# Non-local attention block on one core: plain float32 scores in two row tiles, second product ten chunks behind, turns unrolled

**Profiler page.** How to read it: one execution, slowest core, us unless ns; L and a number is a source line. 1 busy time by engine, 2 the same in 40 slices (tenths; PEclk the granted TensorE clock), 3 DMA queues, 4 the chain that set the end, 5 groups by cost and what they waited for, 6 DMA issues and landing times.

```text
span 2583.8 us, 34252 instructions
## 1 busy us (share of the span) xinstructions
PE 2548.4 (99%) x10692; PEld 1298.5 (50%) x10692; DVE 2086.9 (81%) x2687; ACT 1493.8 (58%) x2660; POOL 185.0 (7%) x122
## 2 busy tenths in 40 slices
PE   6999999999999999999999999999999999999998
PEld 3555555555555555555545555555555555555553
DVE  6888788888887788888978888887888888877875
ACT  4655555555555555555565555555555555555553
POOL 2100000000000000000130000000000000000000
PEclk9999999999999999999999999999999999999999
DMA  2000000000000000000130000000000000000001
GB/s 53 4 6 3 3 3 3 6 3 3 3 6 3 3 3 6 3 3 11 48 94 10 4 3 3 6 3 3 3 6 3 3 3 5 4 3 3 0 0 37
DMA packets 16301, 24.21 MB, mean 9 GB/s; under 512 B 3136, under 2 KB 9280, under 8 KB 16272
## 3 DMA queue, kind: packets, MB, share of 16 engines
q1 hardware_dynamic: 15504, 22.43, 3.2%
q10 hardware_dynamic: 624, 1.18, 0.2%
q0 software_dynamic: 144, 0.25, 0.0%
HBM read 19.12 MB, written 4.72 MB: 9 GB/s over the span
## 4 chain that ended last, share of the span: by engine, by line
PE 96%; DVE 2%; ACT 1%; issue 0%; DMA 0%; POOL 0%; SPq 0%; ACTq 0%; POOLq 0%
PE ring L395 48%; PE zbank L411 45%; PE zbank L423 1%; DVE neg_max L660 1%; PE zbank L431 1%; PE ring L375 1%; ACT probs L536 0%; DMA acc<-x 0%; DVE x_parts L625 0%; ACT x_whole L501 0%; POOL x_parts L819 0%; DVE bn L709 0%; DVE g_chunk L592 0%; PE zbank L441 0%; DVE y L585 0%
## 5 line engine op out<-in xcount | busy, mean ns | idle before, releaser
L536 ACT ACTIVATE probs<-ring,neg_max 128x1024 f32<-128x1024 f32 x1296 | 1429.9, 1111 | 1029.9 <-PE zbank L411 1004.3
L660 DVE TENSOR_REDUCE neg_max<-ring 128x1 f32<-128x1024 f32 x1296 | 1505.2, 1216 | 112.0 <-PE ring L395 107.6
L411 PE MATMUL zbank<-probs,v_scaled 128*64 128x512 f32 x5184 | 1207.5, 601 | 3.2 <-DVE v_scaled L695 3.2
L395 PE MATMUL ring<-x_parts,y_high 128*128 128x512 f32 x2592 | 866.9, 415 | 7.3 <-ACT probs L536 5.0
L395 PE MATMUL ring<-x_parts,y_low 128*128 128x512 f32 x2592 | 807.8, 393 | 0.0
L411 PEld LDWEIGHTS zbank<-probs,v_scaled 128*64 128x64 f32 x5184 | 334.5, 136 | 656.2 <-issue 635.9
L395 PEld LDWEIGHTS ring<-x_parts,y_high 128*128 128x128 f32 x2592 | 430.9, 188 | 398.2 <-ACT probs L536 342.6
L395 PEld LDWEIGHTS ring<-x_parts,y_low 128*128 128x128 f32 x2592 | 486.6, 188 | 112.5
L655 DVE TENSOR_TENSOR acc<-zbank,acc 128x512 f32<-128x512 f32 x414 | 285.6, 690 | 316.1 <-PE zbank L411 314.6
L837 POOL TENSOR_TENSOR v_scaled<-v,factor 128x384 f32<-128x384 f32 x96 | 139.7, 1476 | 2242.3 <-DVE factor L698 2242.3
L536 ACT ACTIVATION_READ_ACCUMULATOR probs<-ring,neg_max 128x1 f32 x1296 | 257.3, 199 | 0.0
(11 more groups left out here) (64 smaller groups left out, 312.9 us busy)
## 6 DMA issues: line engine op xcount, KB each, us to landing
x_group<-x SPq DMA_DIRECT2D x96, 96.0 KB, 2.4
g_chunk<-x SPq DMA_DIRECT2D x36, 128.0 KB, 2.7
out<-acc SPq DMA_DIRECT2D x36, 128.0 KB, 2.3
acc<-x SPq DMA_DIRECT2D x18, 128.0 KB, 2.7
acc<-x ACTq DMA_DIRECT2D x3, 384.0 KB, 8.3
acc<-x SPq DMA_DIRECT2D x3, 384.0 KB, 10.4
wide_weights_sb<-wide_weights POOLq DMA_DIRECT2D x1, 129.5 KB, 8.0
theta_half<-theta_T POOLq DMA_DIRECT2D x2, 32.0 KB, 8.0
```

Source lines behind the costliest of these rows:

```text
L395: last = nc.tensor.matmul(ring[:, place, h * HALF:(h + 1) * HALF], part[:, rep % 2, b, :], x_parts[:, n0:n0 + HALF], start=(part is y_high ...
L411: last = nc.tensor.matmul(zbank[h * C:(h + 1) * C, z_bank(rep, ("z", j)), :], v_scaled[:, j, b, :], probs[:, G * j + b, h * HALF:(h + 1) * ...
L536: nc.scalar.activation(probs[:, k, :], ring[:, place, :], ACT.Exp, bias=neg_max[:, rep % 2, k:k + 1], accum_out=chunk_sum[:, k:k + 1]).the ...
L660: nc.vector.tensor_reduce(neg_max[:, rep % 2, k:k + 1], ring[:, ring_place(rep, ("s", k)), :], AX.X, ALU.max, negate=True).then_inc(max_ta ...
```

**Timings so far.**

- time, median of 3 runs: 2584.35 us (2584.16 to 2585.5)
- profiled execution: span: 2583.8 us
- TensorE matmul busy: 2548.4 us, 99%
- VectorE busy: 2086.9 us, 81%
- ScalarE busy: 1493.8 us, 58%
- GpSimd busy: 185.0 us, 7%
- granted TensorE clock, mean: 0.999

**Reference program.**

```
def _L0_conv_ref(frame, theta_w, theta_b, phi_w, phi_b, W_w, W_b):
    x = conv1x1(frame, theta_w, theta_b).reshape(B, Cc, N).transpose(0, 2, 1)
    y = conv1x1(frame, phi_w, phi_b).reshape(B, Cc, N)
    scores = jnp.einsum('bnc,bcm->bnm', x, y)
    attn = jax.nn.softmax(scores, axis=1)
    z = jnp.einsum('bnm,bmc->bnc', attn, x)
    z = z.transpose(0, 2, 1).reshape(B, Cc, H, Wd)
    return conv1x1(z, W_w, W_b)

# _gn: group norm over 32 groups of 2 channels
x = x + _L0_conv_ref(_gn(x), theta_w, theta_b, phi_w, phi_b, W_w, W_b)
```

**Patch.**

- Scores: plain float32, without high and low parts. The two halves of a chunk lie on partitions 0 to 63 and 64 to 127 (`g`), and each is multiplied with the 64 rows of `y` that lie on the same partitions: two row tiles of 64x128, each into its own half of a ring slot.
- theta is folded into phi: `A_T` is made once from both weights, so that the scores are `y` times the normalised input `g` itself, and the stage that made x from `g` (`x_chunk`, `copy_x`, `round_x`, `split_x`) is gone. GpSimd normalises the chunks of `g` and the column groups.
- `probs` has twelve chunk slots. The second product of a chunk comes ten chunks after its scores, and its addition to `acc` eleven.
- The y and v of the next turn are made in ring slot 0, between the matmuls of the second product at chunk 5.
- All of `v_scaled` is made by GpSimd, in three pieces; before, VectorE made the first.
- All 48 turns are written out; before, two turns stood in a loop.

```diff
+SLOTS = 12
+Z_LAG = 10
+ADD_LAG = Z_LAG + 1
+PREPARE = 5
-        probs = sb("probs", [P, UNITS, CHUNK])
-        x_parts = sb("x_parts", [P, N], F32R)
+        probs = sb("probs", [P, SLOTS, G, CHUNK])
+        g = sb("g", [P, NCH, HALF])
...
+        def turns(turn):
+            for t in range(TG + 1):
+                turn(t)
...
         @block.tensor
-                for part in (y_high, y_low):
-                    for h in range(2):
-                        n0 = j * CHUNK + h * HALF
-                        last = nc.tensor.matmul(ring[:, place, h * HALF:(h + 1) * HALF],
-                                                part[:, rep % 2, b, :], x_parts[:, n0:n0 + HALF],
-                                                start=(part is y_high), stop=(part is y_low))
-                last.then_inc(scores_made, 1)
+            def scores(t, k):
+                j, b = k // G, k % G
+                if UNITS * t + k >= RING:
+                    pe.wait_ge(probs_made, UNITS * t + k - RING + 1)
...
+                for r in range(2):
+                    rows = slice(r * C, (r + 1) * C)
+                    last = nc.tensor.matmul(ring[:, b, r * HALF:(r + 1) * HALF], y[rows, t % 2, b, :], g[rows, j, :],
+                                            start=True, stop=True)
+                last.then_inc(scores_made, 1)
+
+            def second_product(t, j, between):
+                c = NCH * t + j - Z_LAG
+                group, at = place(c)
+                if at in v_piece_at:
+                    pe.wait_ge(v_made, len(V_PIECES) * group + v_piece_at[at] + 1)
+                if c >= 2 and t < TG:
+                    pe.wait_ge(added, c - 1)
...
+                for b in range(G):
+                    for h in range(2):
+                        last = nc.tensor.matmul(
+                            z_place(c)[h * C:(h + 1) * C, :], v_scaled[:, group % 2, at, b, :],
+                            probs[:, c % SLOTS, b, h * HALF:(h + 1) * HALF], start=(b == 0), stop=(b == G - 1))
+                    if b == 0:
+                        between()
+                last.then_inc(z_done, 1)
+
+            def make_yv(t):
...
+                lower, upper = x_group[0:C, parity, :], x_group[C:P, parity, :]
+                for b in range(G):
+                    for half in range(2):
+                        m0 = b * P + half * C
+                        last_v = nc.tensor.matmul(ring[half * C:(half + 1) * C, 0, b * C:(b + 1) * C],
+                                                  lower[:, m0:m0 + C], WX_T[0:C, :], start=True, stop=True)
+                        if b == 0:
+                            last_y = nc.tensor.matmul(ring[half * C:(half + 1) * C, 0, HALF:HALF + GM],
+                                                      A_T[C:P, :], upper, start=True, stop=True)
...
+            def turn(t):
+                for j in range(NCH):
+                    if t < TG:
+                        for k in range(G * j, G * j + G):
+                            scores(t, k)
...
+                    if NCH * t + j >= Z_LAG:
+                        second_product(t, j, between)
...
         @block.scalar
+                for j in range(NCH):
+                    if NCH * t + j >= SLOTS:
+                        act.wait_ge(z_done, NCH * t + j - SLOTS + 1)
+                    for b in range(G):
+                        k = G * j + b
+                        act.wait_ge(max_taken, UNITS * t + k + 1)
+                        nc.scalar.activation(probs[:, (NCH * t + j) % SLOTS, b, :], ring[:, b, :], ACT.Exp,
+                                             bias=neg_max[:, t % 2, k:k + 1],
+                                             accum_out=chunk_sum[:, t % 2, k:k + 1]).then_inc(probs_made, 1)
...
         @block.vector
+            def turn(t):
                 for j in range(NCH):
+                    if NCH * t + j >= ADD_LAG:
+                        add_z(t, j)
...
+                    for k in range(G * j, G * j + G):
+                        take_max(t, k)
+                        if k == 0 and t:
+                            join_sums(t - 1, (t - 1) % 2)
+                    if j == NCH - 1:
+                        join_maxima(t)
+                    if j == PREPARE and t < TG - 1:
+                        take_yv(t)
...
         @block.gpsimd
+            def turn(t):
+                if t:
+                    parity = (t - 1) % 2
+                    pool.wait_ge(factor_made, t)
...
+                    for j0, j1 in V_PIECES:
+                        nc.gpsimd.tensor_tensor(
+                            v_scaled[:, parity, j0:j1, :, :],
+                            v[:, parity, :, :].unsqueeze(1).to_broadcast([P, j1 - j0, G, C]),
+                            factor[:, j0:j1, :].unsqueeze(3).to_broadcast([P, j1 - j0, G, C]),
+                            ALU.mult).then_inc(v_made, 1)
+                if t < TG - 1:
+                    normalise_group(t)
```

More of the change, by code:

```diff
@@ L51, in attention_kernel @@
     SWAP = GROUPS - 1
-    assert C * 2 == P and N % CHUNK == 0 and N % GM == 0 and GROUPS % 2 == 0 and B == 2
+    LAST = TG * NCH - 1
+    TAIL = TG * NCH - Z_LAG
+    assert C * 2 == P and N % CHUNK == 0 and N % GM == 0 and B == 2
+    assert UNITS % RING == 0
     with ExitStack() as ctx:
@@ L105, in attention_kernel @@
         spread = sb("spread", [P, 1])
-        second = sb("second", [P, 1])
+        second = sb("second", [P, B])
         variance = sb("variance", [P, 1])
@@ L116, in attention_kernel @@
         zbank = ctx.enter_context(nc.psum_tensor("zbank", [P, 2, HALF], F32))
-        z_wide = zbank[:, :, :].rearrange("p k n -> p (k n)")
         weights_loaded = sem("weights_loaded")
         x0_loaded = [sem(f"x0_loaded{k}") for k in range(NCH // LOAD)]
+        x_group_loaded = [sem(f"x_group_loaded{k}") for k in range(2)]
+        stage_loaded = sem("stage_loaded")
         acc_loaded = [sem(f"acc_loaded{j}") for j in range(NCH)]
[L124 to L129, removed]
-        half_stat_made = sem("half_stat_made")
[L131 to L140, removed]
+        out_stored = [sem(f"out_stored{j}") for j in range(NCH)]
+        table_ready = sem("table_ready")
+        weights_full = sem("weights_full")
+        weights_made = sem("weights_made")
+        bn_taken = sem("bn_taken")
+        half_stat_made = sem("half_stat_made")
+        second_made = sem("second_made")
+        mean_full = sem("mean_full")
+        mean_made = sem("mean_made")
+        variance_full = sem("variance_full")
+        variance_read = sem("variance_read")
+        rstd_made = sem("rstd_made")
+        stat_step = sem("stat_step")
+        g0_ready = sem("g0_ready")
+        g_ready = sem("g_ready")
+        group0_ready = sem("group0_ready")
+        group_ready = sem("group_ready")
+        y_full = sem("y_full")
+        v_full = sem("v_full")
+        yv_read = sem("yv_read")
         scores_made = sem("scores_made")
@@ L169, in prepare_slot @@
[L169 to L213, removed]
@@ L217, in z_order @@
[L217 to L242, removed]
@@ L244, in z_bank @@
[L244 to L273, removed]
+        V_PIECES = ((0, 1), (1, 3), (3, NCH))
@@ L275, in attention_kernel, with place, z_place @@
+        v_piece_at = {j0: i for i, (j0, _) in enumerate(V_PIECES)}
+        LINKS = 4
+        def place(c):
+            return c // NCH, c % NCH
+        def z_place(c):
+            if c < TAIL:
+                return zbank[:, c % 2, :]
+            at = (c - TAIL) % (2 * RING)
+            return ring[:, at // 2, at % 2 * HALF:(at % 2 + 1) * HALF]
+        def turns(turn):
+            for t in range(TG + 1):
+                turn(t)
         block = ctx.enter_context(nc.Block())
@@ L334, in _, with load_stage @@
-            for batch in range(B):
-                t0 = batch * GROUPS
-                turn(t0, t0, batch)
-                with sp.Fori(t0 + 1, t0 + GROUPS - 3, 2) as t:
-                    turn(t, t0 + 1, batch)
-                    turn(t + 1, t0 + 2, batch)
-                for t in range(t0 + GROUPS - 3, t0 + GROUPS):
-                    turn(t, t, (t + 2) // GROUPS)
-            turn(TG, TG, None)
-            for k in range(2):
-                sp.wait_ge(out_stored[k], 32 * B * len(range(k, NCH, 2)))
+            def load_stage(n):
+                for h in range(2):
+                    sp.dma_start(stage[h * C:(h + 1) * C, :], x_halves[1, h, :, n % NCH, :]
+                                 ).then_inc(stage_loaded, 16)
@@ new lines, in store, with reload @@
+            def store(c):
+                group, j = place(c)
+                sp.wait_ge(added, c + 1)
+                for h in range(2):
+                    sp.dma_start(out_halves[group // GROUPS, h, :, j, :],
+                                 acc[h * C:(h + 1) * C, j, :]).then_inc(out_stored[j], 16)
+            def reload(c):
+                j = c % NCH
+                sp.wait_ge(out_stored[j], 32)
+                for h in range(2):
```

(219 more changed lines are left out.)

491 lines of the change are left out of this document (89 added, 402 removed).

**After the run.** The edit saved 4.5% of the run time.

The kernel after takes 2468.9 us (median of 4 runs, 2466.14 to 2469.56), the kernel before 2584.32 us. The ratio is 0.9551 (95% interval 0.9537 to 0.9564): 115.4 us, 4.5%, less.

The account below looks back on a forecast made before the run. TensorE was taken to bound the kernel: 37 us scores alone, 2321 us for 422 chunks, 27 us last second products, 56 us y and v, 25 us start, 2466 us; with waits at turns 2475 us, range 2410 to 2570.

Parts of the forecast that it names:

- what bounds it: Whole kernel: TensorE stays the bound; VectorE needs 4.3 us a chunk for three maxima and one addition, ScalarE less.
- the new period: Mid-run chunk: second product and new scores together take about 5.5 us, against 5.87 before; 422 chunks are 2321 us.
- a second product unchanged at 2.72 us: Second product of a chunk: 12 plain float32 records of 512 columns, two abreast, stay at 2.72 us.
- scores of 2.8: Scores of a chunk: 12 records in row tiles running abreast, 2.8 us with the changes between row and column tiles.
- strongest counter-case of the forecast: Scores: the two row tiles run one after the other, 5.4 us a chunk, kernel some 3600 us; no separate chance given.
- The smaller one: Changes of tile shape: drains cost 0.3 us a chunk more than allowed, kernel about 2600 us; no separate chance given.
- the lag takes the end of a turn off TensorE's path: Ends of turns: the second product's lag of ten chunks leaves them off TensorE's path; no separate size given.
- For the start 25 us were allowed: Start of the kernel: 25 us, an estimate.
- the ten chunks of scores alone: First ten of 432 chunks: scores without second product, three maxima each, 3.65 us a chunk, 37 us in all.
- y and v take: Making of y and v: about 1.2 us in each of 47 turns, 56 us in all.
- the last ten second products: End of the kernel: the last ten second products add 27 us.
- where the gain lies: Source of the gain: most is 0.37 us a chunk, the rest the vanished preparation of x.

**Why the prediction was right, and which step of it was not.**

**The main cause.** The kernel is bound by TensorE before and after, and it takes 115.4 us less because of two changes that act together and a third beside them. Row tiles shorten the scores of a chunk from 2.97 us (mean) to 2.78, and with the second product ten chunks behind they can do so only with more than ten chunk slots of `probs`: with ten, ScalarE frees the ring slots late and the scores take 2.97 us again. The rest, some 33 us, came at the start and at the change of batch, where the making of x is gone; before, its products held TensorE for 11 us between 1299.8 and 1338.8 us, behind the change of batch. That is read from the chain; no run left out this stage alone. The four combinations of form and order of work (old: a single turn's `probs`, x made, two turns in a loop; new: ten chunks behind, twelve slots, no making of x, turns written out):

| | old order of work | new order of work |
|---|---|---|
| four float32r records a unit | 2584.3 us | 2542.4 us |
| two plain float32 row tiles | 2565.6 us | 2468.9 us |

The form alone gives about 20 us in the old order, and 73.5 us in the new. The new order alone gives 42 us, most of it outside the ordinary turns, which take 52.13 us with it and 52.26 without. Together they give 115.4 us, some 54 more than the sum of the two.

**Right: what bounds it, and the new period.** The forecast built the time from terms of the new kernel: a second product unchanged at 2.72 us, scores of 2.8, a period of 5.5. Measured were 2.73, 2.78 and 5.50 us. The scores in plain float32 have as many records as the float32r ones, and alone on its tile one starts every 0.43 us, against 0.23, so all hung on the two row tiles running abreast: with both matmuls moved to the same 64 rows, the same records took 5.34 us a chunk and the kernel 3617.7 us. That was the strongest counter-case of the forecast (some 3600 us), and its price was right. The smaller one, drains between the tile shapes of 0.3 us a chunk more than allowed, did not come. The Trainium skill says in "TensorEngine Tiling (Array Packing)", Key Properties, that different tiles can load weights and multiply in parallel; these two runs agree, 5.34 against 2.78 us.

**Right: the lag takes the end of a turn off TensorE's path.** At the ends of the ordinary turns TensorE did not wait for `v_scaled`, the weights of the second product. There was little to win: before, the scores of a last chunk took some 0.13 us more than those ahead of it (3.15 after 3.02). TensorE did wait once in the whole run, 2.7 us, at the change of batch, where GpSimd also normalises the new `g`; the second product there took 4.49 us in place of 2.73.

**Right in sum, shifted in its parts: the edges.** For the start 25 us were allowed, and the first scores began at 23.8 us. For the ten chunks of scores alone 37 us were allowed, at three maxima of VectorE each, 3.65 us; the second product began at 68.98 us, 45 us later, in which eleven chunks were scored and the y and v of the next turn made. A chunk took 3.70 us there, but not for the three maxima: the chain is one unit's scores, its maximum and its exponential, after which its slot is free again, so the price was right by luck. The kernel before took 5.24 us a chunk at this place, through VectorE and ScalarE, which also made x. First its chain, then that of the kernel after:

```profile
48.81 0.69 DVE x_parts L625
49.51 1.15 DVE neg_max L660
50.68 1.15 ACT probs L536 x2
53.01 1.02 ACT x_whole L501
54.05 0.69 DVE x_parts L625
...
31.81 1.15 PE ring L245 x4
32.99 1.24 DVE neg_max L426
34.25 1.21 ACT probs L350 x2
35.51 1.15 PE ring L245 x4
```

y and v take 3.69 - 2.73 = 0.96 us a turn (1.2 forecast), and the last ten second products 25.8 us (27 forecast).

**Wrong: where the gain lies.** The forecast said that most of it is 0.37 us a chunk, which over 422 chunks would be 156 us, more than the whole gain and more than the 109 us of gain in the forecast itself. Its 5.87 us for a chunk before was the last chunk of a turn, where ScalarE has the correction between its exponentials (0.22 us at 706.67) and frees the last slot later. The mean over two successive turns, one short and one long, is 5.69 us, so the gain is 5.69 - 5.50, about 0.19 us a chunk, and 83 us in the 45 ordinary turns with the little that y and v save. The other 33 us are 17.6 at the start, 15 at the change of batch and 0.7 at the end. The time came out right because the sum never used the period of the kernel before.

**Not foreseen: what the twelve slots are for.** The forecast credited the lag with the end of a turn only. With ten slots and ScalarE waiting for the second product of the unit just freed, the same kernel takes 2607.8 us, 0.9% slower than the kernel before; with eleven it takes 2466.8 us, as with twelve. The loop is: second product of one unit, three exponentials of 1.1 us, scores of the last unit, next second product. In the old order with row tiles it takes 5.64 us in one turn and 5.70 in the next, so TensorE's 5.51 us could not be had there. With float32r scores of 2.96 us TensorE itself needs 5.69 us, and so the loop was all but hidden: it lengthened the scores from 2.98 to 3.03 us in every second turn. Why the loop differs from turn to turn is open.

**Where the 0.18 us of a chunk lie, and what is open.** The starts of the records say it, here in the kernel before: the scores behind the making of y, which has their 128x128 shape, and scores behind a second product.

```profile
613.54 0.63 PE L395 MATMUL ring<-x_parts,y_high 128*128 128x512 f32 x2
614.01 0.63 PE L395 MATMUL ring<-x_parts,y_low 128*128 128x512 f32 x2
...
616.39 2.80 PE L411 MATMUL zbank<-probs,v_scaled 128*64 128x512 f32 x12
...
625.12 0.72 PE L395 MATMUL ring<-x_parts,y_high 128*128 128x512 f32 x2
625.69 0.63 PE L395 MATMUL ring<-x_parts,y_low 128*128 128x512 f32 x2
...
627.55 0.62 PE L395 MATMUL ring<-x_parts,y_low 128*128 128x512 f32 x2
628.10 2.79 PE L411 MATMUL zbank<-probs,v_scaled 128*64 128x512 f32 x12
```

The kernel after loads the weights of its row tiles in pairs, one for each tile:

```profile
706.30 0.19 PEld L245 LDWEIGHTS ring<-g,y 64*128 64x128 f32 x2 [0.24 <-ACT probs L350]
706.73 0.19 PEld L245 LDWEIGHTS ring<-g,y 64*128 64x128 f32 x2 [0.23 <-issue]
```

Two float32r records take 0.46 us from start to start, two row-tile records 0.43. Six times that is 2.76 and 2.58 us; of the 2.96 and 2.78 us of a chunk, 0.2 is left in both forms. So the row tiles save by the spacing of their records, and the changes of tile shape cost both forms alike. The Trainium skill says in "TensorEngine Tiling (Array Packing)", Key Properties, that a change of tiling mode drains TensorE. The trace agrees: the first two records take 0.57 us behind the column tiles of the second product and 0.47 behind y, and the last two before a second product 0.55. (The chain counts from the end of the product before; its 2.76 us of scores behind y are 2.85 from start to start.) Why a float32r record takes 0.23 us stays open, and so does what the turns written out and GpSimd's making of all of `v_scaled` are worth, as neither was tried alone.

**What to carry to other kernels.**

Two float32 matmuls of 64 rows on the two halves of the partitions cost here a little less than a float32r product in high and low parts (2.78 against 2.96 us a chunk), and need neither the parts nor the work of making them. When the bounding engine is made faster, look for the loop just behind it: a shorter product paid 20 us in the old order, and 73.5 us in the new one, where `probs` has slots beyond the lag. Take the period of a loop from the mean of many turns, not from one chunk of the timeline, nor from one turn.

**What was not expected of the hardware.**

Float32r weight loads of 128x128 stood nearly back to back in the run with float32r scores in the new order, twelve of 0.188 us in 2.61 of 2.96 us, while the row tiles' loads of 64x128 left the load path idle more than half of the time (0.19 us of every 0.43). Whether this is what makes the float32r form longer is not shown. Here is that run's timeline of weight loads:

```profile
622.79 2.61 PEld L246 LDWEIGHTS ring<-g,y 128*128 128x128 f32 x12 [0.81 <-ACT probs L351]
```

Forty-eight turns written out, 28685 recorded instructions without a loop, brought no wait for instructions that the chain shows: its "issue" share is 0%.
